# One tile's variance sums taken a step later, and other reorderings, in a fused attention and FFN kernel on eight cores

## What was changed

The order of the work changes; the arithmetic stays.

- The matmuls of a tile's variance (`var_x`) move from the last step of the next tile to the first step of the tile after that, and `variance` moves with them, behind `extract`.
- In the second step of each half tile, the reducing matmuls of the first step come after eight GEMM matmuls instead of before them.
- `prep(0)` and the two expansions of tile 0 run while q and k are computed, with a second copy of the mask (`dmask0`) loaded ahead; the first `km` masks on GpSimd come ahead of its memsets. Two `sum_w` pieces move behind tile 0's work.
- The router's constants (`iota`, `rbb`, `emi`) are loaded six stores before the attention's end, and VectorE does the last tile's `finish_o`, `fold` and `squares` before it waits for them.
- Corrections go at 8 instead of 7 to a tile in units 5 to 13 (2 to 4 keep 7), so that the last three fall into unit 14; rows 10 to 15 are loaded one tile sooner.

```diff
-SLOTS_U = (4, 10, 16, 22, 28)
-SLOTS_V = (8, 20)
+SLOTS_U = (4, 9, 14, 19, 24, 29)
+SLOTS_V = (10, 21)
+PER = [0, 0, 7, 7, 7] + [8] * 9 + [3, 0]
+ROWS_AFTER = {0: [3], 1: [4], 2: [5], 3: [6], 4: [7], 5: [8], 6: [9, 10], 7: [11], 8: [12],
+              9: [13], 10: [14], 11: [15]}
...
-            if t < 2:
-                return range(0)
-            return range(min(7 * (t - 2), NJ * T), min(7 * (t - 1), NJ * T))
+            return range(sum(PER[:t]), sum(PER[:t + 1]))
...
+                g.wait_ge(s_ve.h, 4)
+                g.wait_ge(s_id.h, 48)
+                g.wait_ge(s_qe.h, 1)
+                km(0)
                 g.wait_ge(s_qe.h, T)
-                g.wait_ge(s_ve.h, 4)
...
-                km(0)
                 vm(0)
...
                 for k in range(NA):
                     store_z(k)
+                    if k == NA - 20:
+                        sy.wait_ge(s_ve.h, 4)
+                        s_c2.inc(sy.dma_start(m["dmask0"], dmask_h.ap()), 16)
...
-                for k in range(NA, NB):
+                for k in range(NA, NB - 6):
                     store_z(k)
-                sy.wait_ge(s_nd.h, NSTEP)
+                sy.wait_ge(s_vm.h, 2 * T)
                 s_c3.inc(sy.dma_start(m["iota"], iota_h.ap()), 16)
...
                     store_y(t)
-                    if t + 3 < T:
-                        load_row(t + 3)
+                    for x in ROWS_AFTER.get(t, []):
+                        load_row(x)
...
-                    if n >= 1:
+                    if n >= 1 and n % 4 != 1:
                         reduce_p(n - 1)
                     for x in range(gemm_mms(n)):
+                        if n % 4 == 1 and x == 8:
+                            reduce_p(n - 1)
                         mm(k, c)
...
-                            if i == 7 and a >= 1:
-                                var_x(a - 1, 2 * a + 1)
+                            if i == 0 and a >= 2:
+                                var_x(a - 2, 2 * a - 1)
...
+                    if t == 12:
+                        v.wait_ge(s_qe.h, T - 3)
+                        v.wait_ge(s_ve.h, 4)
+                        v.wait_ge(s_c2.h, 16)
+                        prep(0)
+                    if t >= 14:
+                        expand(0, t - 14)
...
-                v.wait_ge(s_ve.h, 4)
-                v.wait_ge(s_c2.h, 16)
...
-                prep(0)
-                expand(0, 0)
-                sum_w(8, 3)
                 for a in range(T):
                     if a >= 1:
                         extract(2 * a - 1)
-                    expand(a, 1)
+                    if a >= 2:
+                        variance(a - 2)
+                    if a >= 1:
+                        expand(a, 1)
...
-                    if a >= 1:
-                        variance(a - 1)
+                    if a == 0:
+                        sum_w(8, 2)
+                        sum_w(8, 3)
...
                 extract(2 * T - 1)
+                variance(T - 2)
                 div(2 * T - 1)
+                finish_o(T - 1)
+                fold(T - 1)
+                squares(T - 1)
                 v.wait_ge(s_c3.h, 48)
...
-                finish_o(T - 1)
-                fold(T - 1)
-                squares(T - 1)
```

More of the change, by code:

```diff
@@ L159, in row_home @@
     return t if t < 6 else t - 6
-SLOTS_U = (4, 10, 16, 22, 28)
-SLOTS_V = (8, 20)
+SLOTS_U = (4, 9, 14, 19, 24, 29)
+SLOTS_V = (10, 21)
+PER = [0, 0, 7, 7, 7] + [8] * 9 + [3, 0]
+assert sum(PER) == NJ * T
+ROWS_AFTER = {0: [3], 1: [4], 2: [5], 3: [6], 4: [7], 5: [8], 6: [9, 10], 7: [11], 8: [12],
+              9: [13], 10: [14], 11: [15]}
 def build_program():
@@ L236, in build_program @@
         b1 = place(regT, ("qe0", 2048, BF16), ("qe1", 2048, BF16), ("p0", 2048, BF16),
[L237 to L245, removed]
+                   ("p1", 2048, BF16), ("dmask", 2048, BF16), ("vm0", 512, BF16),
+                   ("vm1", 512, BF16), ("e0", 128, F32), ("ou0", 128, F32))
+        wvat = regT + 8192 + NCH * 258 * 2
+        assert b1 <= wvat
+        b1 = place(wvat, *[(f"km{i}{x}", 128, BF16) for i in range(2) for x in range(2)],
+                   ("qm0", 128, BF16), ("qm1", 128, BF16), ("nm", 128, BF16),
+                   ("nmsw", 128, BF16), ("tq0", 128, BF16), ("tq1", 128, BF16))
+        after_attention = b1
+        place(b1, ("t1q", 128, F32))
+        b1 = place(b1, ("e1", 128, F32), ("ou1", 128, F32), ("rc", 64, F32))
+        place(b1, ("dmask0", 2048, BF16))
+        b1 = place(b1, ("sq", 2048, BF16))
+        assert b1 <= wvat + NCH * 128 * 2
+        b1 = place(b1, ("onef", 128, F32), ("oneb", 128, BF16), ("sxb", 128, F32))
         assert b1 <= regV, (b1, regV)
@@ L249, in build_program @@
               ("rst", T, F32), ("epsc", 1, F32), ("bvc", 1, F32), ("bqc", 1, F32),
-              ("bqs", 32, F32))
+              ("bqs", 32, F32), ("kmx", 1, F32), ("kmn", 1, F32))
         c1 = place(regT, ("btb", D, BF16), ("bb8", D, BF16))
@@ L255, in build_program @@
         c1 = place(c1, ("ars0", 143, F32), ("ars1", 143, F32), ("ars2", 143, F32))
-        assert c1 <= regV, (c1, regV)
+        assert c1 <= after_attention, (c1, after_attention)
         c2 = place(regV, ("rbb", 15, F32), ("iota", 120, BF16), ("emi", 15, I32), ("emf", 15, F32),
@@ L402, in _, with km @@
                 load_w(8)
+                def km(a):
+                    if a >= 2:
+                        g.wait_ge(s_s.h, 8 * (a - 1))
+                    k_ = qk[:, a, 128:256]
+                    s_km.inc(g.tensor_scalar(out=KM[a % 2][0], in0=k_, scalar1=low_, scalar2=high_,
+                                             op0=ALU.mult, op1=ALU.add))
+                    s_km.inc(g.tensor_scalar(out=KM[a % 2][1], in0=k_, scalar1=high_, scalar2=low_,
+                                             op0=ALU.mult, op1=ALU.add))
+                g.wait_ge(s_ve.h, 4)
+                g.wait_ge(s_id.h, 48)
+                g.wait_ge(s_qe.h, 1)
+                km(0)
                 g.wait_ge(s_qe.h, T)
-                g.wait_ge(s_ve.h, 4)
                 s_pz.inc(g.memset(m["onef"], -1.0 / 128))
@@ L414, in _ @@
                 g.wait_ge(s_pz.h, 6)
[L416 to L423, removed]
                 def vm(H):
@@ L490, in _ @@
                     store_z(k)
+                    if k == NA - 20:
+                        sy.wait_ge(s_ve.h, 4)
+                        s_c2.inc(sy.dma_start(m["dmask0"], dmask_h.ap()), 16)
                 sy.wait_ge(s_qe.h, T)
-                sy.wait_ge(s_ve.h, 4)
                 s_c2.inc(sy.dma_start(m["dmask"], dmask_h.ap()), 16)
-                for k in range(NA, NB):
+                for k in range(NA, NB - 6):
                     store_z(k)
-                sy.wait_ge(s_nd.h, NSTEP)
+                sy.wait_ge(s_vm.h, 2 * T)
                 s_c3.inc(sy.dma_start(m["iota"], iota_h.ap()), 16)
@@ L499, in _ @@
                 s_c3.inc(sy.dma_start(m["emi"], em_d.unsqueeze(0).to_broadcast([128, 15])), 16)
-                for k in range(NB, NJOB):
+                for k in range(NB - 6, NJOB):
                     if k in STORE:
@@ L706, in _ @@
                         mm(k, c)
-                        if k == NB and c == 16:
+                        if k == NB and c == 8:
+                            var_x(T - 2, 2 * T - 1)
+                        if k == NB and c == 28:
                             turn_e(2 * T - 1)
@@ L757, in unit_v @@
                         if t >= 2 and c in SLOTS_V:
-                            slot(t, 5 + SLOTS_V.index(c))
+                            slot(t, len(SLOTS_U) + SLOTS_V.index(c))
                     s_vv.inc(te.matmul(out, hwT(t), m["btb"][:, 15 * HW:16 * HW],
@@ L1000, in expand @@
                     own()
+                    if a == 1 and hf == 0:
+                        v.wait_ge(s_c2.h, 32)
                     if a >= 1:
@@ L1005, in expand @@
                         QM[hf].unsqueeze(1).to_broadcast([128, 16, 128]),
-                        m["dmask"].rearrange("p (j d) -> p j d", j=16), ALU.mult))
+                        m["dmask" if a else "dmask0"].rearrange("p (j d) -> p j d", j=16),
+                        ALU.mult))
+                v.wait_ge(s_bqk.h, 32)
+                v.wait_ge(s_wqr.h, NQP)
+                for t in range(T):
+                    v.wait_ge(s_q.h, t + 1)
+                    put(v.tensor_scalar(out=m["sxn"][:, t:t + 1], in0=pS[t % 2][:, 256:257],
+                                        scalar1=-1.0 / D, scalar2=None, op0=ALU.mult))
+                    s_qe.inc(v.tensor_tensor(qk[:, t, :], pS[t % 2][:, 0:256], m["biasqk"],
+                                             ALU.add))
+                    if t == 2:
+                        eye(7)
+                    if t == 10:
+                        eye(8)
+                    if t in (3, 5, 7, 9):
+                        sum_w(7, (t - 3) // 2)
+                    if t in (11, 13):
+                        sum_w(8, (t - 11) // 2)
+                    if t == 12:
```

(20 more changed lines are left out.)

## What the kernel has to compute

```python
q, k, v = x @ Wq + bq, x @ Wk + bk, x @ Wv + bv      # q: 128 x 32 heads, k and v: 128 wide
scores = einsum("bsdh,bse->bsde", q, k)
p = softmax(scores / sqrt(128), axis=-1)
o = einsum('bsde,bse->bsd', p, v)                    # broadcast over the 32 heads
x = layernorm(x + o)
base = x @ base_W.T + base_b                         # 4096 x 4096
probs = softmax(x @ router_W.T + router_b)           # 15 columns
w = expert weights of the top 8, through expert_map
lora = ((x @ A) * w) @ B * 2                         # 8 experts of rank 16
x = layernorm(x + base + lora)
```

## Where the time went without the edit

| what | value |
|---|---|
| median of 3 runs | 1349.26 us |
| the profiled execution: time, span of its slowest core | 1347.99 us, 1346.4 us |
| spans of the eight cores | 1317.7 to 1346.4 us |
| 566 to 711 us (attention): TensorE, VectorE, ScalarE busy | 139.00, 94.55, 103.45 of 145 us |
| 711 to 908 us (attention with most `sum_w`) | 172.51, 152.76, 126.25 of 197 us |
| 908 to 981 us (attention's end) | 69.13, 46.91, 48.80 of 73 us |
| 981 to 1009 us: TensorE busy, granted clock | 18.45 of 28 us, 0.90 |
| 1169 to 1304 us: TensorE, VectorE, ScalarE busy | 127.98, 108.29, 66.71 of 135 us |
| 1304 to 1346 us: TensorE busy, granted clock | 20.82 of 42 us, 0.82 |

### One profiled run, no edit

One profiled execution on the slowest core, in us unless ns is written; L12 is line 12 of the kernel. 1 busy time (PEld: TensorE's weight loads), 2 busy tenths in 40 slices (PEclk: granted clock), 3 DMA queues, 4 the chain that ended last, 5 costly groups with the idle time before them and its releaser, 6 DMA issues.

```text
span 1346.4 us, 27240 instructions; the slowest of 8 cores (1317.7 to 1346.4 us)
## 1 busy us (share of the span) xinstructions
PE 1197.1 (89%) x10197; PEld 908.0 (67%) x10234; DVE 809.5 (60%) x1237; ACT 445.0 (33%) x721; POOL 217.4 (16%) x326
## 2 busy tenths in 40 slices
PE   1499999999999959799998898889969999999893
PEld 0278778888888848566665666556659985555452
DVE  0350017939484855746768777876634544997775
ACT  0011011111111100176776666666711100554464
POOL 4000011111020110100100100100000012655453
PEclk9999999999999979899999999999999999999997
DMA  9999999998989893000210220300353035666676
GB/s 76 139 163 171 171 139 169 148 169 144 171 143 180 138 173 67 17 15 13 48 43 13 42 44 14 75 11 13 77 109 74 14 77 126 233 218 212 208 249 228
DMA packets 81009, 152.67 MB, mean 113 GB/s; under 512 B 13680, under 2 KB 40688, under 8 KB 78704
## 3 DMA queue, kind: packets, MB, share of 16 engines
q0 software_dynamic: 26160, 89.26, 41.5%
q1 hardware_dynamic: 54720, 61.66, 15.4%
HBM read 192.95 MB, written 47.19 MB: 178 GB/s over the span
## 4 chain that ended last, share of the span: by engine, by line
PE 40%; DMA 29%; DVE 15%; issue 10%; ACT 3%; POOL 1%; DVEq 0%; SPq 0%; another core or an unknown queue 0%; ACTq 0%; POOLq 0%
PE pF L574 23%; DMA wqs<-wq 13%; DMA y<-yo 7%; PE pS L611 4%; DVE wqk L951 4%; DMA xT<-xt 3%; DMA z<-za 3%; DVE sq L1056 3%; PE pF L735 3%; PE pN L642 2%; PE pF L569 2%; DVE wr L933 2%; PE pS L626 2%; ACT yo L902 2%; DVE sq L1058 2%
## 5 line engine op out<-in xcount | busy, mean ns | idle before, releaser
L574 PE MATMUL pF<-w,xT 128*128 128x256 bf16 x6656 | 781.2, 276 | 52.2 <-DMA w<-wt 29.4
L574 PEld LDWEIGHTS pF<-w,xT 128*128 128x128 bf16 x6656 | 645.9, 99 | 169.4 <-issue 86.7
L830 ACT ACTIVATE p<-pS 128x1024 bf16<-128x1024 f32 x256 | 248.0, 1020 | 191.4 <-PE pS L626 188.9
L951 DVE TENSOR_REDUCE wqk<-wqs 128x64 bf16<-128x2048 bf16 x64 | 145.0, 2281 | 180.5 <-DMA wqs<-wq 180.5
L810 ACT ACTIVATE za<-pF 128x256 bf16<-128x256 f32 x112 | 42.9, 383 | 366.8 <-PE pF L574 348.1
L933 DVE TENSOR_REDUCE wr<-w 128x64 bf16<-128x2048 bf16 x44 | 160.1, 3651 | 1.5 <-DVE w L924 0.8
L466 POOL TENSOR_TENSOR row<-tm,row 128x512 bf16<-128x512 f32 x96 | 110.5, 1155 | 107.7 <-DVE tm L1216 70.5
L735 PE MATMUL pF<-w,xT 128*128 128x512 bf16 x512 | 126.0, 382 | 0.8 <-DMA w<-wt 0.5
L902 ACT ACTIVATE yo<-row,nm,rs 128x512 f32<-128x512 bf16 x96 | 74.4, 809 | 73.9 <-DMA y<-yo 71.5
L735 PEld LDWEIGHTS pF<-w,xT 128*128 128x128 bf16 x512 | 50.3, 98 | 57.6 <-issue 2.6
L1223 DVE BATCH_NORM_STATS2 bn<-row 128x6 f32<-128x512 bf16 x96 | 66.2, 690 | 25.0 <-POOL row L466 23.2
(11 more groups left out here) (119 smaller groups left out, 877.8 us busy)
## 6 DMA issues: line engine op xcount, KB each, us to landing
w<-wt POOLq DMA_DIRECT2D x64, 512.0 KB, 13.9
wqs<-wq POOLq DMA_DIRECT2D x64, 512.0 KB, 10.9
y<-yo SPq DMA_DIRECT2D x96, 256.0 KB, 3.3
xT<-xt POOLq DMA_DIRECT2D x15, 1024.0 KB, 107.7
y<-y SPq DMA_DIRECT2D x32, 256.0 KB, 4.0
z<-za SPq DMA_DIRECT2D x112, 64.0 KB, 9.2
row<-z SPq DMA_DIRECT2D x16, 448.0 KB, 5.0
z<-zo SPq DMA_DIRECT2D x96, 64.0 KB, 1.5
```

Source lines behind the costliest of these rows:

```text
L574: ins = te.matmul(out[:, 0:HW], xT[:, t, c, :], W[SLOT[h]][:, c, :], start=(c == 0), stop=(kind == "z" and c == NCH - 1))
L830: s_ex.inc(sc.activation(PB[n % 2][:, x * 1024:x * 1024 + 1024], pS[x], AF.Exp, scale=SCALE_Q))
L951: s_wqr.inc(v.reduce_sum(wqk[:, c, 64 * half:64 * half + 64], src, axis=AX.X))
```

## Timing with the edit

New time over old: 0.9639, so faster.

The changed kernel takes 1302.67 us (median of 5 runs), the kernel before in the same comparison 1349.52 us: a ratio of 0.9639, with a 95% interval from 0.9609 to 0.9669. The forecast was 1298 us. One of the five executions of either kernel fell into a slower state of the chip (1359.52 and 1457.45 us), and the ratio is that of the others.

What follows compares the result with a forecast made beforehand. The prediction took TensorE, the busiest engine, to be held up by waits for VectorE. Gains of 27 us in the attention, 9 at its start, 10 at its end and 5 at the kernel's end made 51 us: 1298 us, range 1283 to 1322.

Steps and rivals of the forecast that it cites:

- The attention, forecast 27 us: In the attention, TensorE's waits for VectorE before the variance and reducing matmuls largely go; 27 of 34 us counted.
- both waits lose their cause: Attention: with the variance a tile-step later, TensorE's waits of 19.6 us (variance matmuls) and 14.7 us (reducing matmuls) go.
- the eight GEMM matmuls: Attention: placed ahead of the reducing matmuls, they give VectorE's extraction about another microsecond.
- 34 us: The attention's total from which the forecast counted 27 us as gain; its two named waits are 19.6 and 14.7 us.
- VectorE would be full in the tiles with column sums: Attention tiles with column sums: VectorE, busy 152.76 of 197 us, is nearly full once tiles shorten; 27 of 34 us counted.
- The seam ahead: Attention's start: TensorE's 8.60 us idle goes as work moves beside q and k, the clock stays up; 9 us.
- VectorE waits for the mask: Attention's start: TensorE idles 8.60 us while VectorE waits for the mask and builds the first input.
- The seam behind: Attention's end: the fold no longer waits for the expert map, which cost TensorE 9.41 us and clock behind; 10 us.
- The end, forecast 5 us: Kernel's end: rows loaded and corrected a tile sooner bring the last tile's statistics earlier; 5 us.
- the stores of y set the pace from 1169 us on: Kernel's end: these stores, with four tiles still for ScalarE to write, limit the gain to 5 us.

## Looking back

### Why the prediction was right, and where its reasons were not

The forecast was 1298 us with a range of 1283 to 1322; measured were 1302.67 us. The main cause of the gain is the attention: TensorE's waits there for VectorE fell from 31.2 to 10.1 us and its busy time, through the clock, by 3.4 us (means of the six cores whose traces have all of these matmuls), and the stage fell from 411.4 to 387.0 us on the mean of the eight. The rest are the two seams, 7.9 us ahead of the attention and 10.6 us behind it, and a small net gain at the end.

- **The attention, forecast 27 us, measured 24.4 us.** The size was nearly right, the reason only in part. I had argued that VectorE is late to the half tile's sums because it has itself waited for the variance matmuls, so that both waits lose their cause once the variance comes later, with about another microsecond from the eight GEMM matmuls as a supplement. That step failed. In the kernel before, VectorE waits for the variance matmuls 7 times in the attention (6.8 us in all), each time in a tile without column sums. The 8 waits for the half tile's sums lie in the tiles with column sums, and there VectorE comes to the variance and the next extraction straight from a column sum, without a wait:

```profile
764.23 3.67 DVE L933 TENSOR_REDUCE wr<-w 128x64 bf16<-128x2048 bf16 x1
767.80 0.69 DVE L1074 SCALAR_TENSOR_TENSOR sq<-pM,idm 128x512 bf16<-128x512 f32 x1
...
768.72 0.35 DVE L1011 TENSOR_SCALAR e<-pN,sel 128x128 f32<-128x128 f32 x1
```

  So with the variance later and the reducing matmuls first as before, the waits before the variance matmuls were gone, but those before the reducing matmuls grew from 14.7 to 18.1 us, and the attention took 402.8 us. With the reducing matmuls later and the variance early it took 402.6 us. Means of the six cores, in us:

| kernel | attention | TensorE's waits in it | TensorE busy |
|---|---|---|---|
| before | 411.5 | 31.2 | 380.2 |
| variance later alone | 402.3 | 18.1 | 384.0 |
| reducing matmuls later alone | 402.6 | 23.7 | 378.8 |
| both (the changed kernel) | 387.0 | 10.1 | 376.8 |

  In the waits the two parts nearly add up: 13.1 and 7.5 us alone, 21.1 us together. What does not add up is the busy time for the same matmuls. With the variance later alone it rose by 3.7 us, at a granted clock of 0.94 in each of the eight tiles with column sums; with both parts it fell by 3.4 us, at 1.00. That 27 us were forecast and 24.4 us measured is thus partly luck: the waits fell by 21 us, of 31 and not of 34 us, and the clock, which the forecast left out of this stage, gave the rest. About 2 us of that rest are the quicker matmuls at the attention's start, which the forecast had counted with the seam ahead; by its own terms the attention gave some 22.5 us of 27, and that seam 9.8 us of 9.

  What stands behind the waits is a loop of the two engines in the eight tiles with column sums. TensorE runs from a half tile's first reducing matmuls to the transpose of that half tile's result; from there VectorE runs through the division, the squares, a column sum and the next extraction, and then releases the reducing matmuls. In the kernel before one turn of it is 26.24 us (reducing matmuls at 744.34 and 770.58 us, each after a wait), in the changed kernel 24.65 us (737.72 and 762.37 us). The later variance takes its instructions out of VectorE's part, 0.9 us (767.80 to 768.72 us), and the eight matmuls moved ahead shorten TensorE's part up to the transpose from 13.1 to 12.4 us; together that is the 1.6 us. In the tiles without column sums the variance matmuls were the only stop, and it is gone.

- **VectorE would be full in the tiles with column sums, so some of the waits stay: right in its effect.** 9.9 us of waits stayed, against the 7 us that I had left. With the column sums in the attention cut to an eighth, no wait was left and the attention took 375.6 us, or 23.5 us a tile. In a turn of 24.65 us VectorE waits for TensorE only once, for 1.2 us before the division, so that by estimate its own work with the gaps between its instructions takes 23.4 us, as long as a tile without waits. That bears out "nearly full", though the instructions alone are busy for 20.55 us of the turn. The order has a part in it: a column sum of 3.69 us stands in front of the extraction, while the data of the extraction are there 2.9 us sooner. What moving that sum behind the extraction would give, no run shows; by these numbers it can't be more than about 1.2 us a tile. The Trainium skill says on its page Perfetto Trace Analysis, in the section Tensor Engine Instruction (MATMUL, LD_WEIGHTS), that VectorE, ScalarE and GpSimd are "strict FIFO". The trace agrees, with the extraction begun at 760.51 us, at the end of the column sum, though its matmuls had started at 757.22 us.

- **The seam ahead, forecast 9 us, measured 7.9 us.** The first scores wait 0.75 us instead of 8.60 us, and the 18 matmuls after them run at the higher clock (2.14 us at a granted clock of 1.00, instead of 4.00 us at 0.52). The second gain lies inside the attention's stage, so that it is in the 24.4 us above. The forecast said that VectorE waits for the mask there, and the trace shows no such wait: in the kernel before VectorE took a column sum of 3.58 us from 557.45 us on, during which the mask landed (issued at 557.7 us, 3.2 us to land), and then built the first input from 560.96 to 565.3 us. The change moves both elsewhere.

- **The seam behind, forecast 10 us, measured 10.6 us.** The fold of the last tile no longer waits for the expert map, and TensorE's wait of 9.41 us behind it is gone. So is the lower clock after that wait: the granted clock was 0.79 from 1009 to 1020 us before, and is 1.00 from 973 to 1060 us after. Which of the two moves did it, the constants issued earlier or the fold put ahead of the wait, was not tried apart. In the changed kernel the map's load is issued at 932.2 us and used at 969.0 us, and takes 8.9 us to land; before it was issued at 981.8 us, behind the loads of router and LoRA weights, and took 17.2 us. The Trainium skill, page DMA: Bandwidth & Descriptors, section Issuing engines are not separate DMA queues, says that loads from different engines run on the same 16 DMA engines and interleave; the 17.2 us of a small load behind 3.1 MB issued by another engine agree with it.

- **The end, forecast 5 us, measured 4.7 us net.** The end behind the last unit became 8.9 us shorter and the units 4.2 us longer. I had said that the stores of y set the pace from 1169 us on and limit the gain. That step was wrong: in the changed kernel the chain leaves those stores at 1199 us and is TensorE's own from 1218 us on. ScalarE waits for them as long as before (70.0 us, 71.5 before, on the slowest cores), but the end's chain no longer runs through those waits. What limits the gain is that a unit with eight corrections takes longer: TensorE's waits for the corrections' buffers in the units are 7.5 us on the mean of the cores, 3.5 us with the corrections and the rows' loads put back as before. So put back, the units and the end took 234.9 us against 231.7 us (229.7, 232.8 and 231.0 us in the three other kernels with the changed end); with the rows alone put back they took 240.0 us. So the two moves belong together: the denser corrections alone cost 5.1 us, and the earlier rows give 8.3 us. In the kernel's whole time this part can't be told from zero, 1298.73 us with it undone and 1302.67 us with it, since the first stage alone differed by 9 us between those two executions.

- **The sum.** 51 us were forecast and the stages give 47.4 us without the first, whose difference is not the change's; the medians give 46.9 us.

### What to carry to other kernels

When two engines wait for each other in a loop, taking away one of the waits may move part of the lost time into the next one, and a longer stop there may cost clock as well: here two parts shortened a stage by 8.7 us each and by 24.4 us together, so try them together before dropping either. Look in the trace for the wait that an explanation needs: that VectorE was late through a wait of its own could have been refuted before the change, since it had no such wait in the tiles in question. Read what stands ahead of a late instruction on its own engine, and count the gaps between its instructions: an engine that was busy for 77% of the stage (296.19 of 387.40 us) still set the pace of eight tiles. And denser work in late slots pays only if its inputs are moved by the same distance.

### What was unexpected of the hardware

Stops of a few microseconds in an otherwise busy stretch can cost as much again in clock. With the variance later but the reducing matmuls first, stops of 1.9 to 3.0 us came in the tiles with column sums. Behind the longest the granted clock was 0.50 and ten matmuls took 2.31 instead of 1.27 us; on the slowest core the attention had 8.3 us more of busy time than in the changed kernel, beside 8.2 us more of waiting. In the changed kernel stops of 0.9 to 2.0 us came at the same places, and over the attention the granted clock was 1.00 on all eight cores.

The length of the stop alone does not decide it. In the kernel before, on its slowest core, two stops of the same length at the same place of a tile were followed by either clock: 1.00 from 718.1 to 721.1 us, 0.50 from 826.0 to 829.0 us.

```profile
718.09 0.40 PE L642 MATMUL pN<-p,vm 128*32 128x512 bf16 x4 [2.33 <-DVE e L1015]
718.42 1.27 PE L574 MATMUL pF<-w,xT 128*128 128x256 bf16 x10
...
825.95 0.62 PE L642 MATMUL pN<-p,vm 128*32 128x512 bf16 x4 [2.35 <-DVE e L1015]
826.50 2.31 PE L574 MATMUL pF<-w,xT 128*128 128x256 bf16 x10
```

What makes the difference is not shown by these runs.
